# A graph attention layer: the last rows' tail reordered, a shorter root, a store in four pieces

### Which function is being tuned?

```python
h = relu(layernorm(x))
# hyperbolic maps and two weight matrices give h (8192 x 256) and the logits
e = h @ a_att[:F] + (h @ a_att[F:]).T
att = softmax(where(adj > 0, e, -9e15), axis=1)
h_prime = att @ h
emb = proj(elu(h_prime))
out = expmap0(sigmoid(logmap0(emb)))
return x + out
```

### What does the change do?

There are four edits. The last two units of the last block, not only the last one, are multiplied row group by row group. In `root`, two Newton steps instead of three follow a start value with another constant, and the first step carries a factor. In `normalise_row` an operation moves ahead of the reciprocal, and `elu_row` follows its own row at once. The last block's rows are finished by `finish_by_rows`, column 0 first, and stored in four pieces, each when its row group is done.

```diff
-SQRT_MAGIC = float(0x1FBD1DF5)
+SQRT_MAGIC = float(0x1FBD1DF5 - 100000)
+SQRT_SHIFT = 1.0 - 2.9e-4
...
-                for b in range(2):
-                    store_rows(BLOCKS - 2 + b, b)
-                for b in range(2):
-                    sp.wait_ge(stored[b], 16 * (BLOCKS // 2))
+                store_rows(BLOCKS - 2, 0)
+                for k in range(RT):
+                    sp.wait_ge(rows_ready, BLOCKS + k)
+                    sp.dma_start(out_rows[BLOCKS - 1, :, k, :], xt[1][:, k, :]).then_inc(stored[1], 16)
+                sp.wait_ge(stored[0], 16 * (BLOCKS // 2))
+                sp.wait_ge(stored[1], 16 * (BLOCKS // 2 - 1 + RT))
...
             def multiply_by_rows(ib, b, u):
                 for k in range(RT):
-                    for j in range(UT):
-                        t = u * UT + j
+                    for t in range(u * UT, TILES):
...
-                    if last and u == UNITS - 1:
-                        multiply_by_rows(ib, b, u)
+                    if last and u >= UNITS - 2:
+                        if u == UNITS - 2:
+                            multiply_by_rows(ib, b, u)
                         continue
...
-                for _ in range(3):
+                for shift in (SQRT_SHIFT, 1.0):
                     own(dve.reciprocal(rec, dst))
-                    own(dve.tensor_tensor(rec, rec, half, ALU.mult))
-                    own(dve.scalar_tensor_tensor(out=dst, in0=dst, scalar=0.5, in1=rec, op0=ALU.mult, op1=ALU.add))
+                    own(dve.scalar_tensor_tensor(out=rec, in0=rec, scalar=shift, in1=half, op0=ALU.mult, op1=ALU.mult))
+                    own(dve.scalar_tensor_tensor(out=dst, in0=dst, scalar=0.5 * shift, in1=rec,
+                                                 op0=ALU.mult, op1=ALU.add))
...
-                own(dve.tensor_tensor(den, den, empty, ALU.add))
+                own.go(dve.tensor_tensor(den, den, empty, ALU.add))
                 if k == 0:
                     after(dve, tanh_ready, j * RT)
+                own.go(dve.scalar_tensor_tensor(out=hrow[:, k, :], in0=hmean[:, :], scalar=empty,
+                                                in1=acc[b][k][:, D:2 * D], op0=ALU.mult, op1=ALU.add))
+                own.settle(1)
                 own.go(dve.reciprocal(rden, den))
-                own(dve.scalar_tensor_tensor(out=hrow[:, k, :], in0=hmean[:, :], scalar=empty,
-                                             in1=acc[b][k][:, D:2 * D], op0=ALU.mult, op1=ALU.add))
+                own.settle(1)
...
+            def finish_by_rows(j, pair, b):
...
+                dve.scalar_tensor_tensor(out=xt[b][:, :, 0], in0=ch, scalar=0.5, in1=xt[b][:, :, 0],
+                                         op0=ALU.mult, op1=ALU.add)
+                for k in range(RT):
+                    dve.scalar_tensor_tensor(out=xt[b][:, k, 1:D], in0=erow[b][:, k, 1:D], scalar=sh[:, k:k + 1],
+                                             in1=xt[b][:, k, 1:D], op0=ALU.mult, op1=ALU.add).then_inc(rows_ready, 1)
...
                 for k in range(RT):
                     normalise_row(j, 1, k)
-                    if k > 0:
-                        elu_row(j, 1, k - 1)
-                elu_row(j, 1, RT - 1)
+                    elu_row(j, 1, k)
                 elu_norm(j)
                 tanh_scale(j)
                 sigmoid(j, 1)
-                finish(j, j // 2, 1)
+                finish_by_rows(j, j // 2, 1)
```

More of the change, by code:

```diff
@@ L270, in gnn_kernel @@
         WIDE_PRE = UT + 1
-        N_NORM, N_NORM_WIDE, N_ROOT, N_SCALE, N_SIG, N_FIN = 18, 14, 12, 2, 2 * 4 + 11, 4
+        N_NORM, N_NORM_WIDE, N_ROOT, N_SCALE, N_SIG, N_FIN = 18, 14, 9, 2, 2 * 4 + 8, 4
         A, B = slice(0, 40), slice(40, TILES)
@@ L1161, in finish @@
                 assert own.n == N_FIN
+            def finish_by_rows(j, pair, b):
+                own = Chain(dve, v_fin, j * N_FIN)
+                dve.wait_ge(norm_ready, j + 1)
+                dve.wait_ge(cosh_ready, j + 1)
+                dve.wait_ge(xt_loaded[b], (pair + 1) * 16)
+                ex, inv, sh, ch, rn = [e8[:, i, 0:RT] for i in (10, 11, 12, 13, 14)]
+                own(dve.reciprocal(inv, ex))
+                own.go(dve.tensor_tensor(sh, ex, inv, ALU.subtract))
+                own.go(dve.tensor_tensor(ch, ex, inv, ALU.add))
+                own.settle(1)
+                own(dve.scalar_tensor_tensor(out=sh, in0=sh, scalar=0.5, in1=rn, op0=ALU.mult, op1=ALU.mult))
+                dve.scalar_tensor_tensor(out=xt[b][:, :, 0], in0=ch, scalar=0.5, in1=xt[b][:, :, 0],
[3 more added lines that the diff above has]
+                                             in1=xt[b][:, k, 1:D], op0=ALU.mult, op1=ALU.add).then_inc(rows_ready, 1)
             def mean_row():
```

### Where does the old version spend its time?

One profiled execution on the slowest core, in us unless ns is written; L12 is line 12 of the kernel. 1 busy time (PEld: TensorE's weight loads), 2 busy tenths in 40 slices (PEclk: granted clock), 3 DMA queues, 4 the chain that ended last, 5 costly groups with the idle time before them and its releaser, 6 DMA issues.

```text
span 1021.9 us, 17271 instructions
## 1 busy us (share of the span) xinstructions
PE 981.3 (96%) x4788; PEld 477.4 (47%) x4788; DVE 819.9 (80%) x1877; ACT 871.3 (85%) x1560; POOL 204.8 (20%) x263
## 2 busy tenths in 40 slices
PE   6997899999999999999999999999999999999990
PEld 5775355444444444444444444444444444444440
DVE  5998898888796987698787879698769878787846
ACT  4787599899898998989898989899898989898952
POOL 0200041222220321222221222132122222120000
PEclk9999899999999999999999999999999999999996
DMA  9940599999997999979998999799998999896000
GB/s 214 227 81 0 83 161 220 206 215 212 215 180 141 190 181 176 170 147 191 166 171 158 199 172 168 137 201 180 172 169 157 183 166 171 158 197 124 1 22 23
DMA packets 157584, 161.04 MB, mean 158 GB/s; under 512 B 5294, under 2 KB 153388, under 8 KB 157484
## 3 DMA queue, kind: packets, MB, share of 16 engines
q0 software_dynamic: 135168, 134.23, 81.0%
q1 hardware_dynamic: 21996, 25.30, 8.9%
q10 hardware_dynamic: 320, 0.52, 0.2%
HBM read 285.86 MB, written 8.39 MB: 288 GB/s over the span
## 4 chain that ended last, share of the span: by engine, by line
PE 91%; DVE 5%; issue 1%; ACT 1%; SPq 0%; DMA 0%; POOL 0%; DVEq 0%; ACTq 0%; POOLq 0%
PE psum L679 85%; PE psum L614 4%; PE psum L604 1%; DVE gbuf L930 1%; PE psum L651 0%; ACT gbuf L397 0%; DVE gbuf L794 0%; DMA xz<-in_x 0%; DVE junk_v L830 0%; DVE gbuf L919 0%; DVE xz L821 0%; DVE raw L939 0%; DVE xz L1089 0%; PE psum L693 0%; DVE xz L1087 0%
## 5 line engine op out<-in xcount | busy, mean ns | idle before, releaser
L679 PE MATMUL psum<-gbuf,ms 128*128 128x512 f16 x4064 | 882.2, 380 | 3.8 <-DVE gbuf L930 3.7
L470 ACT ACTIVATE ms<-mT,s 128x512 bf16<-128x512 bf16 x1024 | 672.3, 711 | 65.3 <-DVE mT L945 21.3
L679 PEld LDWEIGHTS psum<-gbuf,ms 128*128 128x128 bf16 x4064 | 397.7, 98 | 483.5 <-DVE gbuf L930 4.7
L945 DVE STREAM_TRANSPOSE mT<-xz 128x2048 uint32<-128x2048 uint32 x64 | 147.8, 2309 | 46.7 <-ACT ms L470 42.9
L364 POOL DMA_DIRECT2D xz<-in_adj x128 | 107.7, 848 | 357.5 <-DVE mT L945 261.5
L364 POOL DMA_DIRECT2D raw<-in_adj x128 | 96.3, 760 | 358.9 <-DVE mT L945 330.0
L945 DVE STREAM_TRANSPOSE mT<-raw 128x2048 uint32<-128x2048 uint32 x64 | 147.7, 2309 | 20.4 <-ACT ms L470 15.4
L939 DVE TENSOR_SCALAR raw<-raw 128x8192 bf16<-128x8192 bf16 x31 | 70.5, 2274 | 32.5 <-issue 32.4
L939 DVE TENSOR_SCALAR xz<-xz 128x8192 bf16<-128x8192 bf16 x32 | 73.3, 2291 | 1.8 <-DMA xz<-in_adj 1.2
L614 PE MATMUL psum<-wg,gbuf 128*128 128x288 f32 x256 | 67.6, 406 | 1.6 <-DVE wg L774 1.6
L614 PEld LDWEIGHTS psum<-wg,gbuf 128*128 128x128 f32 x256 | 45.9, 189 | 12.5 <-DVE wg L774 1.9
(11 more groups left out here) (157 smaller groups left out, 506.4 us busy)
## 6 DMA issues: line engine op xcount, KB each, us to landing
raw<-in_adj POOLq DMA_DIRECT2D x128, 512.0 KB, 10.8
xz<-in_adj POOLq DMA_DIRECT2D x128, 512.0 KB, 9.1
xz<-in_x SPq DMA_DIRECT2D x16, 512.0 KB, 3.4
out_rows<-xz SPq DMA_DIRECT2D x16, 512.0 KB, 3.0
xz<-in_x SPq DMA_DIRECT2D x28, 256.0 KB, 13.7
xz<-in_x ACTq DMA_DIRECT2D x4, 128.0 KB, 3.0
xz<-in_x SPq DMA_DIRECT2D x4, 128.0 KB, 3.1
gbuf<-in_L_gnn_a_att SPq DMA_DIRECT2D x1, 128.0 KB, 3.3
```

Source lines behind the costliest of these rows:

```text
L470: act.activation(ms[:, (u % 2) * UT + j, :], src, ACT.Copy, scale=factor[:, u * UT + j:u * UT + j + 1]).then_inc(scaled, 1)
L679: i = pe.matmul(acc[b][k][:, :], ms[:, t % SLOTS, k * P:(k + 1) * P], g[:, t, :, :].rearrange("p s d -> p (s d)"), start=(t == 0), stop=(t ...
L945: dve.transpose(mT[u % 2][:, :, :, :], src[:, u % 2]).then_inc(transposed, 1)
```

### How long did it take before?

| what | before |
|---|---|
| median of three runs | 1026.59 us |
| profiled execution, its own time | 1023.53 us |
| its span | 1021.9 us |
| granted TensorE clock, mean | 0.987 of full speed |
| TensorE busy | 981.3 us (96% of the span) |
| ScalarE busy | 871.3 us (85%) |
| VectorE busy | 819.9 us (80%) |
| TensorE's share of the chain that ended last | 91% |
| VectorE's share of it | 5% |

### What was expected?

The prediction took the serial tail behind TensorE, VectorE's rows through the store, as the bound where the change acts. Savings of 3.1 + 1.2 + 1.0 = 5.3 us, from 1025 and 1026.6, gave 1020.5 us, range 1017.0 to 1023.0.

### Did it help?

Change in run time: -0.49%.

The changed kernel took 1021.94 us, the median of five runs (1019.13 to 1023.0), against 1026.59 us (1023.56 to 1027.3) for the kernel before on the same chip. The ratio is 0.9951 with a 95% interval of 0.9934 to 0.9967: 5.0 us less (0.0049 x 1026.59), between 3.4 and 6.8 us.

A forecast was written before the change was run, and what follows sets the result against it.

The forecast's parts named there:

- The rows behind TensorE: VectorE's row work after TensorE's end: only row 3 remains, saving 3.1 us, or 2.0 us if nothing of row 2 drops out.
- Two roots: In the serial tail after TensorE's end: each root loses one Newton step of 0.64 us, saving 1.2 us.
- The store in four pieces: At the kernel's end: three quarters of the store travel under the row passes, only the last is left, saving 1.0 us.
- No gain in the loop from a shorter root: In the loop: VectorE is not the limit, so the shorter root brings nothing there.
- The way to slower: First row group wants 16 scaled tiles within 3.5 us; an 8 us TensorE wait gives about 1029 us; slower 0.03.

### Why was the prediction right?

The forecast was 1020.5 us, in a range of 1017.0 to 1023.0, and faster; measured were 1021.94 us and a ratio of 0.9951 (0.9934 to 0.9967). Its sum, 5.3 us, lies beside the measured 5.0 us (3.4 to 6.8). How near these two came is in part luck: the five runs of either kernel spread over 3.7 to 3.9 us. The surer comparison is the stretch from TensorE's end to the end in the two profiles, 23.09 us before and 18.44 after: 4.65 us less.

The main cause is that with two units by row groups, a row group takes TensorE 3.5 us, longer than VectorE and ScalarE need for its rows (2.6 to 2.7 us, where the rows of the changed kernel followed each other without a gap), so that when TensorE ends, only the last row group is left; and with each row's ELU right behind its own division, nothing of the third row group stands in its way. From TensorE's end to the norm after the ELU it took 6.38 us before and 3.28 after: 3.10 us. With the row groups changed alone it took 4.46 us and the kernel 1024.24 us against 1026.55 (0.9984, 0.9974 to 0.9994); with everything but the row groups changed it took 5.91 us and the kernel 1023.46 us. Neither part brings the 3.10 us alone. The interval of the last of these (0.9955 to 0.9987) overlaps that of the whole change, so the split between the parts rests on the stretches and not on the kernel times.

Point by point:

- *The rows behind TensorE, 3.1 us, and 2.0 us if nothing of row 2 dropped out.* Measured 3.10, and 1.92 with the row groups alone, where row 2's ELU and square still came after row 3's division. Right in both; the second is the case without the new order within the rows.
- *Two roots, one Newton step of 0.64 us less each: 1.2 us.* Measured 0.63 and 0.61 us. The count was one short: `root` is also called at the start, where TensorE waits for what follows it. That wait was 3.66 us before, 3.04 after, and 3.66 with the third step put back. What of these 0.6 us reaches the end stays open. From TensorE's first matmul with the adjacency to its fourth unit, which begins 131 to 135 us into the span, it took 34.81, 32.94 and 34.11 us in the three profiles with the long wait, and 34.33, 34.76 and 34.39 in the three with the short one: no gain shows beside the differences that the clock makes there.
- *The store in four pieces, 1.0 us.* From the first row pass to the end it took 5.97 and 5.94 us with one store in two profiles, and 5.57, 4.88 and 5.10 us with four pieces in three: 0.4 to 1.1 us, less 0.09 us for column 0, which now comes before the passes. The size was set a little high, by an estimate that left out the issuing: the changed kernel's profile has SyncE issuing for 2.46 us, to 1018.69, while the row passes end at 1017.39. From the end of the last issue to the end of the span it took 2.61 us there and 3.80 before, but that issue ended 2.96 us after the first row pass began, against 2.17 before. The store was never put back alone, so its part rests on these stretches. A page of the Trainium skill, "DMA: Bandwidth & Descriptors", in "Anatomy of one DMA", gives a transfer issued by GpSimd a constant part of about 2.0 us and a part that grows with the bytes; these transfers, issued by SyncE, agree in kind: pieces of 128 KB landed 1.9 to 2.7 us after their issue, stores of 512 KB 2.9 us and more, so a quarter of the bytes saves far less than three quarters of the time.
- *No gain in the loop from a shorter root.* Right: from that fourth unit to TensorE's end it took 867.97 to 867.99 us in all six profiles, with two Newton steps or three.
- *The way to slower, TensorE waiting for the 16 scaled tiles.* It did not happen: the last tile was ready 2.4 us before it was wanted (2.4 forecast), and the 64 matmuls ran at 0.218 us each.

The parts behind TensorE's end add up: 3.10 + 1.24 + 0.3 to 1.0 for the store give 4.6 to 5.3 us, against the measured 5.0, with nothing counted for the start.

### What carries over to other kernels?

Where a last stage works group by group behind TensorE, compare the time in which one group comes out of TensorE with the time that the stage takes for it: as soon as the first is longer, one group's latency is left at the end, and the order of work within a group counts for more (here 0.47 us with one unit by row groups, 1.18 with two). Before a helper's saving is summed up, look for all its callers, the start of the kernel included, and ask at each whether a shorter wait there is still a gain further on. Where the start differs by microseconds from run to run, measure a change of the end from the last event that all versions reach in the same way (here the fourth unit, 867.98 us before TensorE's end), not from span to span.

### What did the runs show of the hardware?

The start of the program differs by several microseconds with TensorE's granted clock. The windows view gives the busy time of PE, PEld, DVE, ACT and POOL, the granted clock (1.00 is full speed) and the DMA. Of the kernel before:

```profile
20.00:30.00 10.00, 8.81 (x46) 7.17 (x47) 5.14 (x20) 6.73 (x20) 0.67 (x1) 1.00 1.07 223
...
84.00:96.00 12.00, 11.70 (x55) 9.13 (x56) 9.04 (x37) 8.66 (x22) 0.00 (x0) 1.00 0.00 0
```

and of the kernel after:

```profile
20.00:30.00 10.00, 8.70 (x31) 6.74 (x32) 2.40 (x11) 4.88 (x14) 0.53 (x1) 0.66 1.07 221
...
84.00:96.00 12.00, 10.09 (x43) 7.62 (x42) 7.73 (x36) 8.31 (x22) 0.00 (x0) 0.86 0.00 0
```

with the first matmuls of this stretch in TensorE's timeline, before and after:

```profile
21.18 1.13 PE L596 MATMUL psum<-ms,ones 128*128 128x256 f32 x4 [3.65 <-DVE ms L779]
```

```profile
21.30 2.08 PE L599 MATMUL psum<-ms,ones 128*128 128x256 f32 x4 [3.65 <-DVE ms L782]
```

TensorE sat idle for 3.65 us ahead of this stretch in both, and in the other four profiles as well. The code up to the first product matmul is the same in all six. In two (the kernel before, and the changed kernel with one unit by row groups) the clock stayed at 1.00 in both windows, and the first product matmul came at 96.02 and 96.36 us; in two (the kernel before with two units by row groups, and the changed kernel with two issuing engines) it was 0.83 in the first window, and the matmul came at 98.12 and 97.99; with 0.83 and 0.86 (the changed kernel with a third Newton step) it came at 99.88, and with 0.66 and 0.86 (the changed kernel) at 100.54. So the same wait is followed now by full clock, now for a while by the lower of the two levels (1.2 instead of 2.4 GHz), and the start differs by up to 4.5 us, about as much as the whole change is worth. The Trainium skill's page "TensorE: Matmul & The Clock Gate" says, in "What's actually happening", that one kernel shows different numbers of slow matmuls from run to run; these six profiles agree.

A slower clock is not always a loss further on. Of the kernel before, and of the same kernel with two units by row groups:

```profile
106.24 10.76 PE L679 MATMUL psum<-gbuf,ms 128*128 128x512 f16 x48 [0.86 <-DVE gbuf L930]
121.43 8.75 PE L679 MATMUL psum<-gbuf,ms 128*128 128x512 f16 x32 [2.84 <-DVE gbuf L930]
```

```profile
107.67 12.53 PE L679 MATMUL psum<-gbuf,ms 128*128 128x512 f16 x48 [0.87 <-DVE gbuf L930]
122.86 7.56 PE L679 MATMUL psum<-gbuf,ms 128*128 128x512 f16 x32 [1.06 <-DVE gbuf L930]
```

In the second the granted clock was 0.50 from 105 to 111 us (1.00 in the first), and 48 matmuls took 12.53 us instead of 10.76. The wait for VectorE behind them was shorter by as much, 1.06 instead of 2.84 us; and after this shorter wait 32 matmuls took 7.56 us, after the longer one 8.75. So an execution that was 2.10 us late at its first product matmul was 0.23 us late at its fourth unit (131.06 against 130.83). The changed kernel with a third Newton step went the same way (12.54, 1.06 and 7.56 us), which hides what the longer wait at the start cost it.
